# Switched attention with its scores formed twice: once for the maxima, once with keys on partitions

## What was changed

The scores of all eight groups are formed first, for their maxima alone. The maxima are split in three bf16 parts, turned by TensorE and copied to SBUF. Then the scores are formed again with keys on partitions, and bf16 matmuls add the negated maxima in the same PSUM bank. One 512-column exponential then gives a group's maps, already turned, in one of four slots instead of two. The value products alternate between banks 2 and 3. The ranking of the experts for the outputs stands behind the maxima. The orders of four engines and the table of spare matmuls are new (235 matmuls before, 171 after).

```diff
 def scores(p):
...
-                    pe.wait_ge(p_ok[k], p_ok.n(i, 16 + 2 * p - 1))
+                    pe.wait_ge(nm_ok[k], nm_ok.n(i, 16 + 2 * p - 1))
...
+            def turned_scores(p):
+                b, half = divmod(p, 2)
+                if p == 0:
+                    pe.wait_ge(xnT_ok[k], xnT_ok.n(i, XT_NS))
+                else:
+                    pe.wait_ge(p_ok[k], p_ok.n(i, 16 + 2 * p - 2))
+                    spare(pe, k, 0)
+                    pe.wait_ge(p_ok[k], p_ok.n(i, 16 + 2 * p - 1))
+                for j in range(HQ):
+                    c = (HQ * half + j) * T + b * 128
+                    for r in range(2):
+                        rows = cols(r, 64)
+                        pe.matmul(bank(k, r)[:, cols(j)], kA[rows, c:c + 128], qA[rows, c:c + 128], start=j == 0, stop=False,
+                                  skip_group_check=True)
+                for j in range(HQ):
+                    for r in range(2):
+                        rows = cols(2 * half + r, 32)
+                        e = pe.matmul(bank(k, r)[:, cols(j)], pick4b[rows, j:j + 1].broadcast_to((32, 128)), nmTs[k][rows, cols(b)],
+                                      start=False, stop=True, skip_group_check=True)
...
             def values(u):
                 b, g = divmod(u, 4)
-                if u >= 1:
-                    pe.wait_ge(oa_ok[k], oa_ok.n(i, u - 1))
-                spare(pe, k, 3)
-                pe.wait_ge(pT_ok[k], pT_ok.n(i, u))
+                if u == 0:
+                    pe.wait_ge(vm_ok[k], vm_ok.n(i, 1))
+                if u >= 2:
+                    pe.wait_ge(oa_ok[k], oa_ok.n(i, u - 2))
+                spare(pe, k, 2 + u % 2)
+                pe.wait_ge(p_ok[k], p_ok.n(i, 16 + u))
...
-            yield
-            scores(0)
-            yield
-            mix_values(0)
+            for step, n in ((scores, 0), (scores, 1), (scores, 2), (mix_values, 0), (scores, 3)):
+                yield
+                step(n)
+            yield
+            turn_max()
             yield
             mix_values(1)
-            for u in range(1, 10):
-                if u < 9:
-                    yield
-                    if u == 1:
-                        pe.wait_ge(vm_ok[k], vm_ok.n(i, 1))
-                    pe_turn_map(pe, k, i, 16, u - 1)
-                if u in (2, 4, 6):
-                    yield
-                    scores(u // 2)
-                if u >= 2:
-                    yield
-                    values(u - 2)
+            for step, n in ((turned_scores, 0), (turned_scores, 1), (values, 0), (values, 1), (turned_scores, 2), (values, 2),
+                            (values, 3), (turned_scores, 3), (values, 4), (values, 5), (values, 6), (values, 7)):
+                yield
+                step(n)
...
+            def exponentials(u):
...
+                act.wait_ge(s_ps[k], s_ps.n(i, 40 + u))
+                act.activation(PP[k][:, cols(u % 4, 512)], bank(k, u % 2), ACT.Exp).then_inc(p_ok[k], 1)
...
-            for p in range(5):
-                if p < 4:
-                    for r in range(2):
-                        yield
-                        dve_max(dve, k, i, 16 + 2 * p + r, 4 * (2 * p + r) % 16, bank(k, r), HQ)
...
+            for u in range(8):
+                yield
+                dve_max(dve, k, i, 16 + u, 4 * u, bank(k, u % 2), HQ)
+            yield
+            dve_split_max(dve, k, i, 2)
+            yield
+            for _ in c:
+                yield
             for _ in q:
                 yield
+            for u in range(8):
+                yield
+                divide(u)
```

More of the change, by code:

```diff
@@ L41 @@
     PE=(
[L42 to L45, removed]
+        "0001011010100100001001000000111101011110110101010000011100110111111000010000000001000001110111111101"
+        "1101111010110100100000011100000111111010011111101000001001101011001010010111001111110101001101000110"
+        "1001011111100010100001110000110101010010010011111100011010001101010010010011101011000001111111000001"
+        "010111010001110110000010000001110011100111101110011111"
     ),
     ACT=(
-        "1001010001001011101000110110110000101010010010110111101100011100000101111010001101101100000110011010"
-        "1010101110110001010001011101010000110001101100110110001100011011111101010010010011110001010101001000"
-        "111110100001111100000101100100101010111111"
+        "0001110000001000011011011111010100000011011010011111011100011100000001000111101110111100000000110010"
+        "1110100001110111001101111110010001100100111111000011010011001001001111001010101010000110111010000111"
+        "1100010110010111000100011111"
     ),
     DVE=(
[L53 to L56, removed]
+        "0001110000000011110111110000010100011000100001000011100111101011011110000011110000110011010111111100"
+        "0011000000011111111100001100110010000101010110111011101010011001100110001101010000111110110001010000"
+        "0001001010011010000111010000000111001101011010111110000010111001100011011010101110001011001000100101"
+        "0101010101001101010111001010101111101"
     ),
@@ L61 @@
     SP=(
-        "000010110101011010010101000110111001011101"
+        "001001101010110101010100110100110001011101"
     ),
@@ L68 @@
     (
[3 rows of a table removed]
-    ),
-    (
[3 rows of a table removed]
[3 rows of a table added]
+    ),
+    (
[3 rows of a table added]
     ),
 )
-XN_A0, XN_N0, XN_M0, XN_A1, XN_N1, XN_SW, XN_ML, XN_CF, XN_WA, XN_WA2, XN_M3 = range(11)
+XN_A0, XN_N0, XN_M0, XN_A1, XN_N1, XN_SW, XN_NS, XN_ML, XN_CF, XN_WA, XN_WA2, XN_M3 = range(12)
 VE_A0, VE_M0, VE_A1, VE_SW, VE_ML, VE_HN, VE_CF, VE_WA, VE_WA2, VE_WA3, VE_M3 = range(11)
-XT_A0, XT_N0, XT_O0, XT_M0, XT_A1, XT_N1, XT_O1, XT_SW, XT_ML, XT_CF, XT_WA, XT_OW, XT_WA2, XT_M3 = range(14)
+XT_A0, XT_N0, XT_O0, XT_M0, XT_A1, XT_N1, XT_O1, XT_SW, XT_NS, XT_ML, XT_CF, XT_WA, XT_OW, XT_WA2, XT_M3 = range(15)
 Y_A0, Y_M0, Y_A1, Y_SW, Y_CF, Y_WA, Y_WF, Y_M3 = range(8)
@@ L190, in build @@
         ve, pw = signal("ve", 11), signal("pw", 11)
-        xn_ok, xnT_ps, xnT_ok = signal("xn_ok", 11), signal("xnT_ps", 14), signal("xnT_ok", 14)
+        xn_ok, xnT_ps, xnT_ok = signal("xn_ok", 12), signal("xnT_ps", 15), signal("xnT_ok", 15)
         y_ps = signal("y_ps", 8)
         k_ps, k_ok, v_ps, v_ok, q_ps, q_ok = (signal(n, 3) for n in ("k_ps", "k_ok", "v_ps", "v_ok", "q_ps", "q_ok"))
-        s_ps, nm_ok, p_ok = signal("s_ps", 41), signal("nm_ok", 25), signal("p_ok", 25)
-        pT_ps, pT_ok, o_ps = signal("pT_ps", 9), signal("pT_ok", 9), signal("o_ps", 25)
+        s_ps, nm_ok, p_ok = signal("s_ps", 49), signal("nm_ok", 25), signal("p_ok", 25)
+        pT_ps, pT_ok, o_ps = signal("pT_ps", 1), signal("pT_ok", 1), signal("o_ps", 25)
         ov_ok, ot_ps, o_ok = signal("ov_ok", 4), signal("ot_ps", 4), signal("o_ok", 5)
@@ L258, in build @@
         nparts, nmT = pair("nparts", G * 128, BF16), [g[:, 256:256 + T // 2].bitcast(BF16) for g in gm]
+        nmTs = [a[:, 0:T // 2].bitcast(BF16) for a in xn]
         nwt = w("nw2")
@@ L438, in pe_small_attention @@
             e.then_inc(y_ps[k], 1)
-        def pe_turn_map(pe, k, i, first, u):
-            if u >= 1:
[L443 to L448, removed]
         def pe_mixture0(pe, k, i):
@@ L557, in scores, with turn_max @@
                                       start=j == 0, stop=True, skip_group_check=True)
+                        if j == HQ - 1:
+                            e.then_inc(s_ps[k], 1)
+            def turn_max():
+                pe.wait_ge(nm_ok[k], nm_ok.n(i, 22))
+                spare(pe, k, 0)
+                pe.wait_ge(xn_ok[k], xn_ok.n(i, XN_NS))
+                nb = bank(k, 0)[:, 0:128].bitcast(BF16)
+                for b in range(G):
+                    e = pe.transpose(nb[:, cols(b)], nparts[k][:, cols(b)], identb[:, :])
+                e.then_inc(xnT_ps[k], 1)
+            def turned_scores(p):
[4 more added lines that the diff above has]
+                    pe.wait_ge(p_ok[k], p_ok.n(i, 16 + 2 * p - 2))
+                    spare(pe, k, 0)
+                    pe.wait_ge(p_ok[k], p_ok.n(i, 16 + 2 * p - 1))
[10 more added lines that the diff above has]
+                                      start=False, stop=True, skip_group_check=True)
                         if j == HQ - 1:
@@ L587, in values @@
                         rows = cols(half, 64)
-                        e = pe.matmul(bank(k, 3)[rows, cols(j, D1 + 1)], PT[k][:, 512 * (u % 2) + 128 * j:][:, rows],
+                        e = pe.matmul(bank(k, 2 + u % 2)[rows, cols(j, D1 + 1)], PP[k][:, 512 * (u % 4) + 128 * j:][:, rows],
                                       va65[k][:, n, :], start=True, stop=True, skip_group_check=True,
@@ L778, in pe_wide_attention @@
             spare(pe, k, 3)
-            pe.wait_ge(pT_ok[k], pT_ok.n(i, 8))
+            pe.wait_ge(pT_ok[k], pT_ok.n(i))
             pe.wait_ge(v_ok[k], v_ok.n(i, 2))
@@ L857, in act_turned @@
```

(55 more changed lines are left out.)

## The computation

```python
q = jnp.einsum('btc,hdc->bhtd', x, Wq)
k = jnp.einsum('btc,hdc->bhtd', x, Wk)
gate_v = jnp.einsum('btc,hec->bthe', x, Ws)
w, sel = jax.lax.top_k(gate_v, K)
wsig = jax.nn.sigmoid(w)
oh = jax.nn.one_hot(sel, E, dtype=x.dtype)
mix_v = jnp.einsum('bthk,bthke->bthe', wsig, oh)
proj_v = jnp.einsum('btc,edc->bted', x, Wv)
v = jnp.einsum('bthe,bted->bhtd', mix_v, proj_v)
scores = jnp.einsum('bhid,bhjd->bhij', q * scale, k)
probs = jax.nn.softmax(scores, axis=-1)
attn = jnp.einsum('bhij,bhjd->bihd', probs, v)
gate_o = jnp.einsum('btc,hec->bthe', x, Wd)
_, sel_o = jax.lax.top_k(gate_o, K)
mask_o = jax.nn.one_hot(sel_o, E, dtype=x.dtype).sum(axis=3)
res = jnp.einsum('bthe,bthd,efd->bthf', mask_o, attn, Wo)
return res.sum(axis=2)
```

## The kernel as it stood

| | |
|---|---|
| time, median of 3 runs | 310.67 us (309.95 to 311.23) |
| profiled execution, its own time | 310.38 us |
| span of its slowest core, shown below | 308.6 us |
| PE busy | 265.6 us (86%) |
| DVE busy | 205.5 us (67%) |
| ACT busy | 145.8 us (47%) |
| spare matmuls (L295), of PE's busy time | 33.9 us, 235 matmuls |
| chain that ended last | PE 52%, DVE 20%, DMA 11%, ACT 8% |

### Its profile

How to read it: one execution, slowest core, us unless ns; L and a number is a source line. 1 busy time by engine, 2 the same in 40 slices (tenths; PEclk the granted TensorE clock), 3 DMA queues, 4 the chain that set the end, 5 groups by cost and what they waited for, 6 DMA issues and landing times.

```text
span 308.6 us, 7126 instructions; the slowest of 8 cores (301.9 to 308.6 us)
## 1 busy us (share of the span) xinstructions
PE 265.6 (86%) x2890; PEld 198.7 (64%) x2890; DVE 205.5 (67%) x695; ACT 145.8 (47%) x382; POOL 23.2 (8%) x39
## 2 busy tenths in 40 slices
PE   4999989999969998999889877887789878878776
PEld 3755568878846476787668656766554456766565
DVE  1495067998578137969788453555879775589984
ACT  1504833420331764778985872348322243327830
POOL 4110100000100001000000000000230000020000
PEclk9899999999999999999999997989999998999999
DMA  7999300000000000555996857300000000000001
GB/s 177 294 351 319 125 2 1 0 2 0 3 0 2 2 2 34 169 94 115 205 198 113 164 157 196 71 3 0 0 2 0 0 1 2 0 0 2 1 0 36
DMA packets 46178, 21.95 MB, mean 71 GB/s; under 512 B 41921, under 2 KB 43969, under 8 KB 45890
## 3 DMA queue, kind: packets, MB, share of 16 engines
q1 hardware_dynamic: 46002, 21.20, 26.5%
q10 hardware_dynamic: 144, 0.30, 0.4%
HBM read 15.47 MB, written 6.03 MB: 70 GB/s over the span
## 4 chain that ended last, share of the span: by engine, by line
PE 52%; DVE 20%; DMA 11%; ACT 8%; issue 3%; SPq 2%; POOL 2%; ACTq 0%; DVEq 0%
PE banks L497 5%; PE banks L541 4%; PE banks L295 3%; PE banks L347 3%; PE banks L392 3%; PE banks L379 2%; SPq L1842 2%; PE banks L277 2%; DMA va<-v_d 2%; DMA v_d<-PP 2%; DMA w_sb<-weights 2%; DMA sel_d<-gm 2%; PE banks L343 2%; PE banks L359 2%; DVE nm L1210 2%
## 5 line engine op out<-in xcount | busy, mean ns | idle before, releaser
L295 PE MATMUL banks<-w_sb 128*128 128x256 bf16 x235 | 33.9, 278 | 6.8 <-DMA w_sb<-weights 3.0
L1210 DVE TENSOR_REDUCE nm<-banks 128x4 f32<-128x512 f32 (+1 forms) x50 | 31.4, 672 | 12.5 <-PE banks L347 7.2
L295 PEld LDWEIGHTS banks<-w_sb 128*128 128x128 bf16 x235 | 22.3, 99 | 14.6 <-DMA w_sb<-weights 3.4
L1768 POOL TENSOR_TENSOR mv<-mv,half 128x2 f32<-128x2 f32 x20 | 14.2, 709 | 208.8 <-DVE mv L1107 208.8
L866 ACT ACTIVATE PP<-banks,nm 128x128 f32<-128x128 f32 x68 | 19.8, 409 | 8.5 <-DVE nm L1210 8.4
L497 PE MATMUL banks<-w_sb,qk 128*128 128x128 f32 x160 | 21.7, 276 | 0.0
L903 ACT ACTIVATE PP<-banks 128x512 f32<-128x512 f32 x32 | 17.0, 602 | 8.2 <-PE banks L384 8.2
L497 PEld LDWEIGHTS banks<-w_sb,qk 128*128 128x128 f32 x160 | 20.0, 192 | 0.3
L1277 DVE RECIPROCAL sm<-banks 128x16 f32<-128x16 f32 x8 | 2.1, 257 | 23.3 <-PE banks L401 23.3
L541 PE MATMUL banks<-xnT,w_sb 128*128 128x256 f32 x64 | 14.8, 382 | 0.0
L921 ACT ACTIVATE tmp<-banks 128x256 f32<-128x256 f32 x20 | 7.4, 383 | 13.5 <-PE banks L467 13.4
(11 more groups left out here) (289 smaller groups left out, 597.2 us busy)
## 6 DMA issues: line engine op xcount, KB each, us to landing
w_sb<-weights SPq DMA_DIRECT2D x1, 5631.0 KB, 31.8
w_sb<-weights SPq DMA_DIRECT2D x1, 2505.0 KB
va<-v_d SPq DMA_DIRECT2D x4, 512.0 KB, 6.3
o_d<-oa SPq DMA_DIRECT2D x8, 256.0 KB, 4.6
va<-o_d SPq DMA_DIRECT2D x4, 512.0 KB, 5.1
pv_d<-PP SPq DMA_DIRECT2D x4, 256.0 KB, 2.1
oa<-pv_d SPq DMA_DIRECT2D x4, 256.0 KB, 3.7
v_d<-PP SPq DMA_DIRECT2D x2, 512.0 KB, 5.0
```

Source lines behind the costliest of these rows:

```text
L295: pe.matmul(bank(k, n)[:, cols(c, T)], identb[:, :], bc(identb[:, :], 1, G), start=True, stop=True, skip_group_check=True)
L1210: dve.tensor_reduce(m, b3(scores[:, 0:maps * 128], maps), AX.X, ALU.max, negate=True).then_inc(nm_ok[k], 1)
L1768: pool.tensor_tensor(a, a, half[:, 0:n], ALU.pow).then_inc(pw[k], 1)
```

## Expected

In the switched attention no single engine was taken to bound the whole: PE, ScalarE and a chain of stores and loads take turns. The sum was 310.7 - 6 + 1, given as 305.5 us, range 297 to 314.

## Timing with the edit

Run time went up by 0.66%.

The changed kernel takes 313.38 us (median of 20 runs), the kernel before 311.02 us (median of 20). The ratio is 1.0066, with a 95% interval of 1.0036 to 1.0096: it became slower by 0.7%, where 305.5 us had been forecast.

A forecast was written before the change was run, and what follows sets the result against it.

The forecast's parts named there:

- 18 us go from ScalarE: Switched attention, both lanes: 18.5 us of biased exponentials and 10.1 us of copies give way to 10.4 us of 512-column exponentials.
- TensorE's needed work rises by 2 to 3 us: Switched attention: turning of maps goes (9.7 us), second scores add 9.0 us, 64 small matmuls spreading the maxima add 3 us.
- The spare matmuls are pure filler: Spare matmuls on PE fall from 235 to 171, about 9 us of busy time, mostly in former waits.
- The run ahead of the exponentials: From the values' landing (161.6 us) to the last load's end (187.9 us), 5 to 7 of 26 us were to go.
- The scores and maxima in front cost 1 to 2 us: Ahead of the values' landing, all four score groups and maxima come before the second mixing of values, costing 1 to 2 us.
- The new orders may win or lose a few us elsewhere: The new orders of steps might gain or cost a few us elsewhere in the kernel.
- The sum: Whole kernel: 310.7 - 6 + 1, given as 305.5 us.
- The named way to lose: Maxima on VectorE delay value mixing and store: landings 6 us later, 2 us regained, 315 us; slower by over 0.5%: 0.22.

## Afterwards

### Why the prediction was wrong

The main cause of the measured outcome: the rewritten attention does not shorten the path that sets the end; it lengthens it. With the new orders of steps ahead of and behind it but the old attention the kernel had a ratio of 0.9939 to before, with the rewritten attention 1.0066: a loss of about 1.3% or 4 us, where a gain of 5 us had been forecast. Lane 1 takes 84.1 us for the stage instead of 82.4. The new orders ahead of the attention won 1.0% (ratio 0.9904 with the old attention); those behind it likely cost 0.35%.

Part of the loss goes through the clock granted to TensorE. Over the whole kernel the mean clock went from 0.98 to 0.959, which is 26 instead of 12 us at half speed. Half of that fall belongs to the new orders behind the attention: with them and the old attention the clock was 0.970. The other half, 0.970 to 0.959, comes with the rewritten attention, where the time at half speed from 150 to 200 us went from 5.1 to 13.0 us.

That a kernel with less filler gets a lower clock and takes longer is shown by removing the attention's filler matmuls: with the old attention the ratio rose from 0.990 to 0.998, in the changed kernel from 1.007 to 1.016, with less work for TensorE in both cases. How much the clock costs is an estimate: the cores' spans fall by 1.7 to 2.3 us per 0.01 of clock in these kernels. The 0.011 of the rewritten attention are then about 2 to 2.5 us of its 4, and the 0.021 of the whole are 3.5 to 4.8 us of the 5 us that were lost again behind the orders ahead. What makes up the rest of the attention's 4 us is not shown, and the intervals of the two ratios are wide enough (together about 0.5%) that it may be less.

Point by point:

- **18 us go from ScalarE.** Nearly right: its busy time fell by 15.5 us (the rows of exponentials and copies alone fell from 28.6 to 8.5 us), and an exponential of 512 columns took 595 ns. But ScalarE did not set the pace: it now waits 11.9 us for TensorE in front of those exponentials.
- **TensorE's needed work rises by 2 to 3 us.** Undersized: the second scores took 10.7 us, the spreading 3.4, the turning 9.7 us before, so 4.4 us more. Part of it goes with the lower clock (313 ns a matmul against 283 for the first scores). Leaving the second scores out did not make the kernel clearly faster (ratio 1.0047 against 1.0066), and the clock fell further, to 0.937.
- **The spare matmuls are pure filler, and 9 us of them go "in former waits".** They fell from 33.9 to 27.7 us, by 6.2 us. Their removal was booked as harmless, and this step failed in kind: taking out those that stand in the attention lowered the clock and made two kernels slower. The prediction had no term for the clock at all, though the profile of before showed it at 0.86 over 188 to 212 us. What the 64 dropped ones cost is not shown: with 43 more put into the attention of the changed kernel the clock rose to 0.972, but the ratio, 1.0026 (0.9976 to 1.0075), is not clearly below 1.0066.
- **The run ahead of the exponentials shortens the 26 us from the landing of the values to the last load by 5 to 7 us.** This is the step that failed, the term of -6 us in the sum: no more than 0.5 us of it came. First, the load read as the last was not: before, a further one was issued at 191.9 us. Second, that last load did not move. The rows below show the issues of stores and loads of values (v_d) and outputs (o_d); first of before (core 7), then of after (core 4).

```profile
159.37 0.47 SPq L1826 DMA_DIRECT2D v_d<-tmp  x1
162.37 5.97 SPq L1842 DMA_DIRECT2D o_d<-oa  x2
...
191.87 0.37 SPq L1845 DMA_DIRECT2D va<-o_d  x1
```

```profile
150.81 5.36 SPq L1823 DMA_DIRECT2D v_d<-tmp  x2
...
172.29 4.21 SPq L1839 DMA_DIRECT2D o_d<-oa  x4
...
191.38 0.37 SPq L1842 DMA_DIRECT2D va<-o_d  x1
```

  The last store of values is issued earlier, but the first store of outputs 10 us later (172.29 against 162.37 us), and all eight crowd into the end of the stage. The last load is issued at 191.38 against 191.87 us, although the stage was entered 3 to 4 us earlier. So the stage became longer by about what the orders ahead had won. Why the first store of outputs comes later is not shown; VectorE's quantising of two weights stands between the divisions ahead of it, but moving it behind them made the kernel no faster (ratio 1.0071).
- **The scores and maxima in front cost 1 to 2 us.** Of the right kind. TensorE's waits in the changed kernel, 113 to 212 us, show them: total, times, longest.

```profile
PE banks L628 <- DMA va<-o_d: 2.9, 2, 2.5
PE banks L594 <- issue: 2.7, 2, 2.0
PE banks L559 <- DVE nparts L1276: 1.5, 1, 1.5
PE banks L296 <- DVE oa L1419: 1.5, 1, 1.5
```

  1.5 us is the wait for the split maxima, which ends at 147.4 us, and in the 7 us behind it come 0.7 and 2.0 us in the second mixing of values, for nothing that the profile names. On this core the clock first fell right behind them, at about 155 us. Before, no wait of TensorE between 140 and 180 us was longer than 0.9 us, on core 4 or core 7.
- **The new orders may win or lose a few us elsewhere.** They won 3 us ahead of the attention, the one gain of the change; behind it they likely cost 1 us, and brought 13.0 instead of 3.6 us at half speed between 200 and 230 us, with the old attention as with the new.
- **The sum.** 310.7 - 6 + 1 is 305.7, not 305.5 us; the slip changes nothing.
- **The named way to lose** was a late mixing and store of the values, behind the maxima of all groups, 315 us. The time came near that, but not by that way: the values' stores were not late, and moving two value groups or the quantising in the orders brought nothing (ratios 1.0091 and 1.0071).

The Trainium skill, page "TensorE: Matmul & The Clock Gate", section "A second HAM failure mode: psum-queue depth-cycling", tells of a kernel whose TensorE idles often and shortly between groups of matmuls, so that the clock swings between its two levels. The trace agrees in kind: on core 4 of the changed kernel no single wait of TensorE from 113 to 212 us is over 2.5 us, and its clock goes down and up four times between 154 and 224 us. The same page, section "HAM oscillation — how this bites in real kernels", counts half of the time at the lower level as lost. Measured here it is less: 0.01 of clock is about 6.2 us at half speed (2 x 0.01 x 310), and by the spread of the cores it goes with 1.7 to 2.3 us of span, so about 0.3 to 0.4 us for each. That part of this time is waiting, which no clock shortens, would explain it, but was not tested.

What stays open: which part of the rewrite lets the clock fall, and what lengthens the stage beside it. In the rewrite two things changed at once, the waits of 1.5 and 2.7 us ahead of the first fall, and the kind of work (9.7 us of 128-row turning gave way to matmuls of 64 and 32 rows). The kernel with 43 more spare matmuls speaks for the waits: it has the same kinds of matmul, 12 of the spares fill the wait for the split maxima, and from 150 to 200 us it spent 3.6 instead of 13.0 us at half speed. But its attention took lane 1 85.0 us all the same. The wait called "issue" was not traced to a cause, and neither was the fall that the orders behind the attention bring.

### What to carry to other kernels

Work taken from an engine that is not the limit may win nothing, and it can cost time if TensorE's clock falls with it: read the granted clock by stretch, before and after, beside the busy times. Filler matmuls in a tuned kernel are a part of its balance; a change that drops them, or moves them, needs a term for the clock in its sum, priced from the cores of the kernel's own runs. Ask of each stretch with a low clock which edit brought it: here half of the fall came with the orders behind the rewritten stage. When orders and an algorithm change together, splice the new orders onto the old algorithm first: here that showed a gain of 1% which the rewrite then hid.

### What the runs showed of the hardware

- Two kernels became slower when filler matmuls, whose results nobody reads, were taken away: 66 of them in one (0.990 to 0.998 of before, clock 0.981 to 0.968), 34 in the other (1.007 to 1.016, clock 0.959 to 0.938).
- Cores of one chip that run the same program differ in granted clock, and their spans go with it: in the profiled execution of the changed kernel 310.9 us at 0.940 and 303.9 us at 0.972. The tie is loose: another core at 0.972 took 307.8 us.
- In the second mixing of values of lane 1, TensorE paused (on core 4 after 53 of 64 small matmuls) for 1.99, 1.64, 0.79, 1.44 and 0 us on cores 4, 0, 1, 2 and 6, with nothing in the profile that released it.
